# All pixels in tiles of 8x16 up to the feed-forward part, the small kernel on a tile and a ring, and attention's shift behind the queries

## What was changed

The host hands over x already in turned tiles of 8 rows by 16 columns, 128 pixels on the partitions, and the large kernel reads the halves where ScalarE and VectorE write them. The small kernel becomes two accumulating groups of three products of 448 columns: one over the tile's 128 pixels, one over a ring of 112 pixels around it, two wide, which ten DMAs for each pair of channels assemble from the neighbouring blocks of the tile (six from the tile, four for the corners from the ring itself). Its taps come in five DMAs for each pair instead of one, from lines that 48 small VectorE operations write into a buffer that GpSimd clears first. The moves of the results back to rows, the buffers for them and the masks for the unused partitions are gone; the small kernel's output is copied by two ScalarE operations like the large one's. The feed-forward part takes tiles of 8 rows by 56 columns as its 448 tokens. In attention, VectorE does the operation called shifts after the queries in a round and not before them.

```diff
-PITCH = 72
-PIX = PITCH + HW
 COLS = B * ROWS
 KL, KS = 31, 5
 TR, TC = 8, 16
+PIX = TR * TC
 RBLOCKS, CBLOCKS = HW // TR, 4
+LAST_COLS = HW - (CBLOCKS - 1) * TC
 BROW = RBLOCKS * B
 STEP = TR + KL + 1
 LARGE_AT = TC * STEP + TR
 RUN = 3 * TC * STEP
 LINE = RUN + (TC - 1) * STEP + TR
-STRIDE = 2 * PITCH
-SMALL_RUN = 2 * STRIDE + PIX
-SMALL_LINE = SMALL_RUN + PIX
-SMALL_AT = 125
+EDGE = KS // 2
+EDGE_ROWS, EDGE_COLS = TR + 2 * EDGE, TC + 2 * EDGE
+SMALL_COLS = EDGE_COLS + TC - 1
+PARTS_OF_PAIR = 4
+SMALL_ROW = SMALL_COLS * TR * PARTS_OF_PAIR
+SMALL_LINE = EDGE_ROWS * SMALL_ROW
+SMALL_AT = TC - 1
+SIDE = EDGE * EDGE_COLS
+RING_PIX = 2 * SIDE + 2 * EDGE * TR
+BLOCK_ROW = RBLOCKS + 1
+GROUP = (CBLOCKS + 1) * BLOCK_ROW
+LEAD = BLOCK_ROW + 1
+TILE_RUN = (4 * GROUP + LEAD) * B
+RING_BLOCKS = 3 * GROUP + (CBLOCKS - 1) * BLOCK_ROW + RBLOCKS
+RING_RUN = (RING_BLOCKS + 2 * BLOCK_ROW) * B
...
 def load_small_taps(sp, small_lines, channel_buffers, n):
 
     (x_c, taps, small_taps, x_loaded, t_loaded, small_loaded) = channel_buffers
-    sp.dma_start(small_taps[n % SMALL_RING][:], bass.AP(small_lines.tensor, small_lines.offset + 4 * n * SMALL_LINE,
-                                                        [[1, PIX], [SMALL_LINE, 4], [1, SMALL_RUN]])).then_inc(small_loaded[n % SMALL_RING], 16)
-
-
-def load_pair(sp, x_pix, channel_buffers, n):
+    at = small_lines.offset + n * SMALL_LINE
+    rows = lambda row, col, sizes: bass.AP(small_lines.tensor, at + row * SMALL_ROW + col * TR * PARTS_OF_PAIR, sizes + [[1, PIX * PARTS_OF_PAIR]])
+    centre, ring = small_taps[n % SMALL_RING][:, 0], small_taps[n % SMALL_RING][:, 1]
+    for to, source in (
+            (centre, rows(EDGE, EDGE, [[TR * PARTS_OF_PAIR, TC], [SMALL_ROW, TR]])),
+            (ring[0:SIDE], rows(0, 0, [[TR * PARTS_OF_PAIR, EDGE_COLS], [SMALL_ROW, EDGE]])),
+            (ring[SIDE:2 * SIDE], rows(EDGE + TR, 0, [[TR * PARTS_OF_PAIR, EDGE_COLS], [SMALL_ROW, EDGE]])),
+            (ring[2 * SIDE:2 * SIDE + EDGE * TR], rows(EDGE, 0, [[TR * PARTS_OF_PAIR, EDGE], [SMALL_ROW, TR]])),
+            (ring[2 * SIDE + EDGE * TR:RING_PIX], rows(EDGE, EDGE + TC, [[TR * PARTS_OF_PAIR, EDGE], [SMALL_ROW, TR]]))):
+        sp.dma_start(to, source).then_inc(small_loaded[n % SMALL_RING], 16)
+
+
+SMALL_LOADS = 5
...
+                    whole, some = slice(PIX - LAST_COLS * TR, PIX), slice(0, PIX - LAST_COLS * TR)
+                    sp.dma_start(x_in[whole, n % XRING], x_tile[n, whole]).then_inc(x_loaded[n % XRING], 16)
+                    cols = slice(0, (CBLOCKS - 1) * BROW)
+                    sp.dma_start(x_in[some, n % XRING, :, cols], x_tile[n, some, :, cols]).then_inc(x_loaded[n % XRING], 16)
...
+                if n == SMALL_STORED:
+                    act.wait_ge(small_made, 4 * EDGE_ROWS)
+                    act.dma_start(small_lines, small_line[:].rearrange("n a b r v h -> n (a b r v h)")).then_inc(lines_stored, 16)
...
+            pool.memset(small_line[:], 0.0).then_inc(small_cleared, 1)
...
+            def rows_of_small():
+                for row in range(EDGE_ROWS):
+                    first, last = max(0, row - TR + 1), min(KS - 1, row)
+                    at = TR - 1 - row + first
+                    to = small_line[:, row, SMALL_AT:SMALL_AT + KS, at:at + last - first + 1]
+                    halves = (to[:, :, :, :, half].rearrange("n a b v -> n v a b") for half in range(2))
+                    yield (*halves, ws[:, :, :, first:last + 1])
+
+            def small_high(dve):
+                dve.wait_ge(small_cleared, 1)
+                for hi, lo, w in rows_of_small():
+                    for v in range(2):
+                        dve.tensor_scalar(hi[:, v], w[:, v], W_SCALE, None, ALU.mult).then_inc(small_made, 1)
+
+            def small_low(dve):
+                dve.wait_ge(small_made, 2 * EDGE_ROWS)
+                for hi, lo, w in rows_of_small():
+                    for v in range(2):
+                        dve.scalar_tensor_tensor(lo[:, v], w[:, v], W_SCALE, hi[:, v], ALU.mult, ALU.subtract).then_inc(small_made, 1)
...
-        pix_x = sb("p2_pix_x", [PIX, RING, TR // 2, 2, 2, BROW], F16)
+        ring_x = sb("p2_ring_x", [RING_PIX, RING, RING_RUN], F16)
...
+        in_blocks = lambda t: t.rearrange("p v (j n) -> p v j n", n=BROW)
+        by_block = lambda t: t.rearrange("p (j n) -> p j n", n=BROW)
+        by_image = lambda t, j: t[:, 0:COLS].rearrange("p (q b) -> p q b", b=B)[:, j.start * RBLOCKS:j.stop * RBLOCKS]
+        image_first = lambda t, j: t.rearrange("p (b q) -> p q b", b=B)[:, j.start * RBLOCKS:j.stop * RBLOCKS]
+        WHOLE, PARTLY = slice(0, CBLOCKS - 1), slice(CBLOCKS - 1, CBLOCKS)
 
         def halves_of_x(n, half):
 
-            return pix_x[:, n % RING, :, :, half, :].rearrange("p m v n -> p v m n")
+            whole = tile_x[:, n % RING, :]
+            return bass.AP(whole.tensor, whole.offset + (half * GROUP + LEAD) * B,
+                           [list(whole.ap[0]), [2 * GROUP * B, 2], [BLOCK_ROW * B, CBLOCKS], [1, BROW]])
+
+        def blocks(t, n, v, half, lead):
+
+            at = ((2 * v + half) * GROUP + lead) * B
+            whole = t[:, n % RING, at:]
+            return bass.AP(whole.tensor, whole.offset, [list(whole.ap[0]), [BLOCK_ROW * B, CBLOCKS], [1, BROW]])
...
+        def shifted(eng, n, to, source, first, count, step, from_block, to_block, length):
+
+            per_to = RING * RING_RUN
+            per = RING * TILE_RUN if source is tile_x else per_to
+            at = n % RING * (TILE_RUN if source is tile_x else RING_RUN)
+            eng.dma_start(bass.AP(ring_x[:].tensor, ring_x[:].offset + to[0] * per_to + n % RING * RING_RUN + to_block * B,
+                                  [[to[1] * per_to, count], [1, length * B]]),
+                          bass.AP(source[:].tensor, source[:].offset + first * per + at + from_block * B,
+                                  [[step * per, count], [1, length * B]])).then_inc(x_moved[n % RING], 16)
+
+        def edges_moved(eng, n):
+
+            eng.wait_ge(hi_made, n + 1)
             eng.wait_ge(lo_made, n + 1)
-            before(eng, large_made, 2 * (n - RING) + 2)
-            source, to = pix_x[:, n % RING, :, :, :, :], tile_x[:, n % RING, :, :, :, :]
-            per, run = RING * 4 * COLS, 4 * BROW
-            for j in range(CBLOCKS):
-                cols = min(TC, HW - TC * j)
-                for e in parities:
-                    rows = bass.AP(source.tensor, source.offset + (PITCH * e + TC * j) * per, [[per, cols], [run, TR // 2], [1, run]])
-                    eng.dma_start(bass.AP(to.tensor, to.offset + e * per + j * run, [[2 * per, cols * TR // 2], [1, run]]),
-                                  rows).then_inc(x_moved[n % RING], 16)
+            before(eng, conv_done, 2 * (n - RING) + 2)
+            for side, first, down in ((0, TR - EDGE, 1), (1, 0, -1)):
+                for row in range(EDGE):
+                    shifted(eng, n, (side * SIDE + EDGE * EDGE + row, EDGE), tile_x, first + row, TC, TR,
+                            LEAD - BLOCK_ROW + down, 0, RING_BLOCKS + 2 * BLOCK_ROW)
+            for side, first, right in ((0, (TC - EDGE) * TR, 1), (1, 0, -1)):
+                shifted(eng, n, (2 * SIDE + side * EDGE * TR, 1), tile_x, first, EDGE * TR, 1,
+                        LEAD + BLOCK_ROW * right, BLOCK_ROW, RING_BLOCKS)
+
+        def corners_moved(eng, n):
+
+            eng.wait_ge(x_moved[n % RING], MOVES * 16 * (n // RING) + EDGES * 16)
+            for side in range(2):
+                edge = side * SIDE + EDGE * EDGE
+                for to, first, right in ((side * SIDE, edge + (TC - EDGE) * EDGE, 1), (edge + TC * EDGE, edge, -1)):
+                    shifted(eng, n, (to, 1), ring_x, first, EDGE * EDGE, 1, BLOCK_ROW + BLOCK_ROW * right, BLOCK_ROW, RING_BLOCKS)
...
-            staggered(C, [(first_of_pair(load_next), MOVE), (first_of_pair(move_to_tiles), MOVE), (load_rest, MOMENTS),
-                          (end_of_pair(move_rows), MOMENTS), (end_of_pair(load_next_small_taps), MOMENTS)])
+            staggered(C, [(first_of_pair(load_next), MOVE), (first_of_pair(lambda n: edges_moved(sp, n)), MOVE), (end_of_pair(lambda n: corners_moved(sp, n)), MOVE), (load_rest, MOMENTS),
+                          (end_of_pair(load_next_small_taps), MOMENTS)])
...
-            pool.memset(in_image[:], 1.0).then_inc(masks_made, 1)
-            pool.memset(in_end[:], 1.0).then_inc(masks_made, 1)
-            pool.wait_ge(masks_made, 2)
-            pool.affine_select(out=in_image[:], in_=in_image[:], compare_op=ALU.is_ge, fill=0.0, base=HW - 1,
-                               pattern=[[0, 1]], channel_multiplier=-1).then_inc(masks_made, 1)
-            pool.affine_select(out=in_end[:], in_=in_end[:], compare_op=ALU.is_ge, fill=0.0, base=-PITCH,
-                               pattern=[[0, 1]], channel_multiplier=1).then_inc(masks_made, 1)
-            pool.wait_ge(masks_made, 4)
```

(106 more changed lines are left out.)

139 lines of the change are left out of this document (41 added, 98 removed).

## The program it belongs to

```python
def _dw_conv_bn(x, w, gamma, beta):            # depthwise, "same" padding
    y = jax.lax.conv_general_dilated(x, w, ..., feature_group_count=C)
    mean = jnp.mean(y, axis=(0, 2, 3), keepdims=True)
    var = jnp.var(y, axis=(0, 2, 3), keepdims=True)
    return (y - mean) * jax.lax.rsqrt(var + EPS) * g + b
...
# x is (16, 96, 56, 56), w_large (96, 1, 31, 31), w_small (96, 1, 5, 5)
n = _ln_c(x)                                    # over the channels
x = x + _dw_conv_bn(n, w_large, ...) + _dw_conv_bn(n, w_small, ...)
t = _to_tokens(x)
t = t + _L0_ffn_ref(_ln_t(t), W1, b1, W2, b2)   # binary weights, absmax in groups of images
x = _from_tokens(t, x)
x = x + _L1_conv_ref(_ln_c(x), ...)             # attention in windows of 7x7
...
# x = x + mixture of experts on the tokens
```

## Baseline

| | before |
|---|---|
| time, median of 3 | 1693.21 us (1690.2 to 1717.55) |
| profiled execution, time | 1676.35 us |
| its span, slowest core | 1674.6 us (cores 1660.4 to 1674.6) |
| PE busy | 1501.1 us, 90% |
| DVE, ACT, POOL busy | 1259.1, 1041.3, 454.2 us |
| DMA | 210.66 MB in 150349 packets |
| granted clock, 350 to 870 us | 1.00 |
| DMA share, 350 to 870 us | 1.00, 224 GB/s |

### Its profile

How to read it: one execution, slowest core, us unless ns; L and a number is a source line. 1 busy time by engine, 2 the same in 40 slices (tenths; PEclk the granted TensorE clock), 3 DMA queues, 4 the chain that set the end, 5 groups by cost and what they waited for, 6 DMA issues and landing times. The chain is left out here.

```text
span 1674.6 us, 35471 instructions; the slowest of 8 cores (1660.4 to 1674.6 us)
## 1 busy us (share of the span) xinstructions
PE 1501.1 (90%) x12978; PEld 1021.4 (61%) x12978; DVE 1259.1 (75%) x2603; ACT 1041.3 (62%) x1547; POOL 454.2 (27%) x617
## 2 busy tenths in 40 slices
PE   5859999899999999999987889968888886799998
PEld 2326777677777777777764535535666664566665
DVE  6775677577776767677747979878888885588887
ACT  3535555455555555555545659947888884687886
POOL 1000122122222122222228811003555554112110
PEclk9989999999999999999998989978999997699999
DMA  8899999999999999999920000000000000012112
GB/s 253 219 230 226 231 230 238 206 245 226 238 238 238 236 226 238 226 238 245 225 64 1 1 1 1 1 1 2 3 3 2 3 3 2 22 49 55 55 56 59
DMA packets 150349, 210.66 MB, mean 126 GB/s; under 512 B 64420, under 2 KB 113192, under 8 KB 150050
## 3 DMA queue, kind: packets, MB, share of 16 engines
q1 hardware_dynamic: 121196, 113.70, 29.3%
q10 hardware_dynamic: 28982, 94.69, 24.5%
HBM read 178.03 MB, written 3.80 MB: 109 GB/s over the span
## 5 line engine op out<-in xcount | busy, mean ns | idle before, releaser
L514 PE MATMUL p_large<-tile_x,p_matrices 128*128 128x240 f16 (+5 forms) x1440 | 425.6, 296 | 2.6 <-DMA tile_x<-p_pix_x 2.6
L515 PE MATMUL p_large<-tile_x,p_matrices 128*128 128x240 f16 (+5 forms) x1440 | 425.6, 296 | 0.0
L516 PE MATMUL p_large<-tile_x,p_matrices 128*128 128x240 f16 (+5 forms) x1440 | 425.5, 295 | 0.0
L588 ACT ACTIVATE p_matrices<-taps 128x1920 f16<-128x1920 f16 x96 | 172.3, 1795 | 37.6 <-issue 37.4
L487 POOL TENSOR_TENSOR x<-x,p_small_part 128x336 f32<-128x336 f32 x47 | 43.0, 915 | 561.6 <-ACT p_small_part L642 545.6
L514 PEld LDWEIGHTS p_large<-tile_x,p_matrices 128*128 128x128 f16 x1440 | 144.9, 101 | 51.0 <-issue 3.3
L516 PEld LDWEIGHTS p_large<-tile_x,p_matrices 128*128 128x128 f16 x1440 | 141.0, 98 | 48.8 <-issue 0.6
L515 PEld LDWEIGHTS p_large<-tile_x,p_matrices 128*128 128x128 f16 x1440 | 141.0, 98 | 48.3 <-issue 0.6
L1790 POOL TENSOR_TENSOR a_p_lo<-a_p_f,a_p_hi 128x384 f16<-128x384 f32 x128 | 114.2, 913 | 128.1 <-ACT a_p_f L1641 127.4
L686 DVE BATCH_NORM_STATS2 p_part<-p_y 128x6 f32<-128x448 f32 x96 | 60.2, 627 | 116.6 <-PE p_means L566 70.0
L514 PE MATMUL p_small<-p_pix_x,small_taps 128*128 128x336 f16 (+2 forms) x480 | 126.5, 279 | 19.1 <-DVE p_pix_x L666 12.5
(11 more groups left out here) (354 smaller groups left out, 4001.6 us busy)
## 6 DMA issues: line engine op xcount, KB each, us to landing
taps<-lines ACTq DMA_DIRECT2D x186, 480.0 KB, 8.8
x_c<-in_x_pix SPq DMA_DIRECT2D x48, 448.0 KB, 9.1
small_taps<-small_lines SPq DMA_DIRECT2D x48, 416.0 KB, 7.4
tile_x<-p_pix_x SPq DMA_DIRECT2D x285, 56.0 KB
p_x_in<-in_x_pix SPq DMA_DIRECT2D x40, 392.0 KB
m_gates<-gates SPq DMA_DIRECT2D x16, 588.0 KB, 5.2
x<-in_x_rev SPq DMA_DIRECT2D x12, 672.0 KB, 10.0
p_y_rows<-p_y SPq DMA_DIRECT2D x285, 21.0 KB
```

Source lines behind the costliest of these rows:

```text
L514: pe.matmul(out, t_hi, hi, start=first, stop=False)
L515: pe.matmul(out, t_hi, lo, start=False, stop=False)
L516: return pe.matmul(out, t_lo, hi, start=False, stop=last)
L588: act.activation(spread_to(c, 0), every_shift(c, 0), ACT.Copy).then_inc(hi_spread, 1)
```

## Measured

The kernel now needs 4.6% more time.

The kernel after takes 1771.7 us, median, against 1705.4 us of the kernel before on the same chip, or 1.046 times as long (95% interval 1.039 to 1.053; the ratio leaves disturbed executions out). The forecast was 1640 us and faster.

The account below looks back on a forecast made before the run. TensorE, busy 519.18 of 520 us, was taken to bound the convolution, with the DMA engines also full; savings of 53 + 10 less 8 made 55 us, giving 1640 us, range 1618 to 1670.

Parts of the forecast that it names:

- The saving on TensorE: Small kernel in the convolution: six products of 448 columns instead of 15 products save 0.55 us a channel, 53 us over 96.
- The step that failed: Rival for the size, in the convolution: transfers at 224 GB/s set the pace, 45 us saved instead of 53, about 1647 us.
- The way to a slower kernel: Convolution: the ring's moves land late, TensorE stands 1 us in each of 48 pairs; about 1700 us, chance of slower 0.05.
- Slower products at a lower clock: Convolution: TensorE's clock might fall along with its waits for late ring moves; no separate size given.
- The seam: From statistics to convolution: the mask goes and the large kernel no longer waits for moved tiles, 6 us saved.
- The convolution's end: End of the convolution stage: the trip of the last result back to rows falls away, 4 us saved.
- The 8 us charged to the statistics: Statistics: 5 us lost to storing padded lines of small taps, 3 us to shorter packets and 48 small VectorE operations.
- The later stages: Feed-forward and attention after the convolution: their changes were taken as zero, give or take 5 us.

## Review

### Why the prediction was wrong

The forecast was 1640 us, faster than before by 3%; the kernel became slower by 4.6%, with 1771.7 us.

**The main cause.** The DMA engines were as full as TensorE before the change, and the new transfers, narrow ones waiting on one another, didn't use them fully. Before, a pair of channels took 15.4 to 15.7 us with TensorE busy almost without a gap and a DMA share of 1.00 to 1.04. Afterwards TensorE needs 14.2 us for a pair, as the kernel shows whose large taps' loads were cut to a quarter, but a pair took 17.2 us at a DMA share of 0.87. Two properties of the new transfers left the engines idle. The order: SyncE issues the ring's corner moves behind a wait for edge moves that it has just issued, 273.3 us of waiting over 47 pairs, which with 12 us of issues made its queue a loop of 17.65 us; the loads of the small taps stand behind that wait, and TensorE stood 85.7 us for them. The shape: moves of 4 partitions, and tap loads of 16 and 40, don't spread over all 16 DMA engines. Their times form a square (the spread kernels put other pixels and taps into the ring, so they price the shape and compute something else):

| | narrow transfers as written | spread over all engines |
|---|---|---|
| corners behind their own edges | 1771.7 us | 1750.9 us |
| corners one pair later | 1711.1 us | 1652.5 us |

With both mended, all bytes still moved and no issue taken away, the kernel takes 0.980 times the time of before (0.972 to 0.988). With neither mended but the engines relieved of most of the large taps' bytes (loads cut to a quarter, which changes the result), it takes 1630.9 us, and 1623.5 with the later corners too. So full engines, the order and the shape act together: without the first, the order costs 7 us in place of 60. Fewer issues help as well: one load of small taps for a pair in place of five, with the corners where they were, took 1708.5 us, where spreading all narrow transfers without taking an issue away took 1750.9.

The Trainium skill (DMA: Bandwidth & Descriptors, Why a DMA increments its semaphore by 16 and not by 1) says that a transfer uses the largest number of engines up to 16 that divides the slowest dimension of both sides, on the lowest-numbered ones; by that rule the corner moves get 4 engines, the loads of 16 partitions 2 and those of 40 partitions 10. The number is borne out by the traces: the kernel with even shapes has 88 more packets under 512 bytes for each pair, exactly the engines that the rule adds, if each engine adds one small packet to a transfer. Which engines they are the trace doesn't say. If they are always the first ones, the busiest carries 241 KB of a pair against a mean of 209, an estimate from the sizes and this rule; that 209 / 241 = 0.87 is the share measured must be chance in part, as with the later corners alone the same sizes reached 0.93. The spread corner moves also have packets of 1208 instead of 4832 bytes and write to 16 partitions instead of 4, and corners and taps weren't spread apart from each other, so how the 59 us divide, and whether the count of engines or of partitions earns them, is open.

**Step by step.** The saving on TensorE, 53 us, was sized well: the small kernel fell from 1.67 to 1.14 us a channel, 51 us over 96, and in the kernel with short loads and later corners the convolution took 691 us where it had taken 754. These 63 us also hold gaps that TensorE had before (473 of 480 us busy from 300 to 780 us).

The step that failed is the one that made full DMA engines a matter of size only: the share of 1.00 was read as 6% fewer bytes, hence 45 us of gain in place of 53. That was nearly right as a limit. The engines' time for a pair, share times length between 300 and 780 us, fell from 1.04 times 15.7, which is 16.3 us, to 1.03 times 14.8, which is 15.3 us, in the kernel with later corners and even shapes, and that kernel gained 40 us over the one before. What was missed is that engines this full have no slack for transfers that wait on one another or use few of them: as written the change used the engines for 0.87 of the time. The bytes of a pair, added up from the sizes of its transfers, fell from about 3490 to about 3340 KB, 4% and not 6%.

The way to a slower kernel was named rightly, ring moves that land late behind waiting corners, but got a chance of 0.05 and 1 us a pair. TensorE's waits came to 90 us over 48 pairs, 1.9 us a pair; 85.7 of them were for the small taps, whose loads queue behind the corners, and only 4.0 for the ring. Slower products at a lower clock added 50 us, which the forecast had named without a price. What pointed to it stood in the diff: a wait on the issuing engine between two groups of transfers.

The seam was to give 6 us: TensorE's wait there was 12.5 us before and 13.5 us after. The mask had been only one of the things waited for; the large products now wait for the matrices. The convolution's end was to give 4 us and gave none: the feed-forward part's first subtraction starts 9.9 us behind the last product before (872.1 to 882.0) and 10.4 us after (955.6 to 966.0). The 8 us charged to the statistics didn't come either, as their last product starts at 104.8 us before and 104.7 us after.

The later stages were taken as zero, give or take 5 us. The feed-forward part lost 13 us, since GpSimd now reads four columns 28 bytes apart: 1577 ns for each of 42 operations, and 866 ns again with adjacent columns, which brought the stage from 100 back to 85 us. The stretch of the attention became 9 us shorter; its only change is the later shifts, but that was not tried by itself.

TensorE's granted clock is no cause of its own, though it took part: the large kernel's products came to 1276.7 us before and 1326.7 us after. The clock was 1.00 from 350 to 870 us before, with hardly a gap; 0.96 after, with gaps, and 0.78 between 180 and 300 us; and 1.00 from 300 to 780 us in both kernels with short loads, where the gaps had all but gone. The kernel that differs from the one after only in the adjacent columns of the feed-forward part had 0.97 between 180 and 300 us, and its convolution took 844 us all the same, against 837.

### What to carry to other kernels

Where TensorE shows no gaps and the DMA share is 1.00, two limits coincide; multiply share by the length of a period and compare it with what TensorE will need, before taking TensorE's saving as a gain. When engines are that full, put other issues between a transfer and the one that depends on it, above all those that the busiest engine waits for (60 us here, though the queue's own wait fell only from 273.3 to 156.5 us). Give small transfers a slowest dimension of a multiple of 16 on both sides (59 us more here, with their packets and partitions changed along with it), and look at the innermost stride whenever a new order of data reaches an engine that was not part of the change.

### What the runs showed of the hardware

A mean DMA share of 0.87 was no room that these transfers could use: between 300 and 780 us they went at 202 GB/s as written, and at 232 GB/s with even shapes and later corners, the total staying at 204 MB. Shares above 1 occur (1.04 before, 1.03 in that kernel), so 1.00 is no hard ceiling of that column.

Small packets tell how widely transfers are spread: the same transfers with slowest dimensions of 16, 32 and 48 in place of 2, 4, 20 and 40 have 21428 packets under 512 bytes in place of 17204.

A third buffer for the small taps made the kernel after 15 us slower (1786.8 us), and no run shows why.

SyncE needed 0.6 to 0.8 us to issue a transfer (2.58 us for 4 corners of 19 KB, 4.61 us for 6 edges of 76 to 84 KB, and 3.63 us for the same 6 with short loads of large taps).

ScalarE's copy of 336 columns out of the accumulators went from 441 to 778 ns when its output instead of its input was the strided side. ScalarE still waited for TensorE, so this cost nothing here.

GpSimd's subtraction with a stride of 28 bytes took 1.82 times as long as with adjacent elements. The Trainium skill (GPSIMD Engine Reference, 7. Performance pitfalls for Q7 kernels) says that reads with a step above 8 bytes cost half as much again for an element; the direction agrees, the size measured here is larger.
